# Decoder layer: the router's products turned round, half of the channel rows made on TensorE, weight decoding moved later

## What was changed

Gate weights become the stationary operand (9 columns) and 512 tokens the moving one, so a group is 4 products into 9 rows; ScalarE copies the rows to SBUF, TensorE turns them back by 4 small transposes, ScalarE copies them into the logits. The mean's part is folded into the gate weights by VectorE ahead of the products, in place of the two `offset` operations. Of odd groups no xT is loaded: TensorE transposes the 16 blocks of the token rows in float32, and ScalarE copies them to xT's place, four copies of 128x512. The three parts of decoding among the statistics go to the experts' loop, where iterations 1, 2 and 3 get one part each in place of none.

```diff
+        turned_by = lambda g: max(g, 0) // 2 * KH
+        x_turns = [p.psum[:, b, :] for b in (4, 5)]
+        as_rows = [p.psum[0:E1, b, :] for b in (0, 1)]
+        as_tiles = [p.psum[:, b, 0:G * E1].rearrange("p (j e) -> p j e", e=E1) for b in (2, 3)]
+        logT = xg[0:E1, RING - 2, 0:2, :].rearrange("p a h -> p (a h)").rearrange("p (a n) -> p a n", a=2)
...
                     wait(sp, stats_ready, (g - XS + 1) * G)
+                    wait(sp, x_turned, turned_by(g - XS + 1))
                     sp.dma_start(x_ring[:, s, :, :], x_view[:, g * G:(g + 1) * G, :]).then_inc(x_in[s], 16)
-                    wait(sp, logits_done, (g - XS + 1) * G)
-                    sp.dma_start(xT_ring[:, s, :, :], xT_view[:, :, g * N:(g + 1) * N]).then_inc(xT_in[s], 16)
+                    if g % 2:
+                        return
+                    wait(sp, logits_done, g - XS + 1)
+                    sp.dma_start(xT_ring[:, s, :, :], xT_view[:, :, g * N:(g + 1) * N]).then_inc(xT_in[s // 2], 16)
...
-                    dve.wait_ge(logits_done, a.stop)
-                    k(dve.tensor_tensor(offset[:, a, :], wide(mv[:, a, 0], E1),
-                                         col[:, :].unsqueeze(1).to_broadcast([P, w, E1]), ALU.mult))
-                    k(dve.tensor_tensor(u[:, a, :], raw_logits[n][:, :, :], offset[:, a, :], ALU.subtract))
+                    dve.wait_ge(u_ready, a.stop // G)
                     left = u[:, a, 0:E]
...
+                dve.wait_ge(sums_psum, 1)
+                dve.scalar_tensor_tensor(gate_w[:, :, :], col_sums.unsqueeze(1).to_broadcast([P, KH, E1]), -1.0 / H,
+                                         gate_w[:, :, :], ALU.mult, ALU.add).then_inc(gate_ready, 1)
                 statistics(0)
                 scale_factors()
-                dve.wait_ge(sums_psum, 1)
-                dve.tensor_copy(col[:, :], col_sums).then_inc(summed_cols, 1)
                 statistics(1)
                 dve.wait_ge(w_in, 32)
                 dec.split(dve, kdec, 0, 2 * z.I)
                 statistics(2)
-                dec.gate_up(dve, kdec, 0, 0)
                 statistics(3)
-                dec.gate_up(dve, kdec, 0, 1)
                 statistics(4)
-                dec.gate_up(dve, kdec, 0, 2)
                 statistics(5)
                 dve.wait_ge(const, N_CONST)
-                dve.wait_ge(summed_cols, 1)
                 squares_of(0)
                 choose(0)
...
-                chunks = [lambda n=n, part=part: gate_up_weights(n, part) for n in range(1, KH) for part in range(3)]
-                quota = {-2: 1, -1: 1, 0: 1, 1: 0, 2: 0, 3: 0, 4: 2, 5: 2, 6: 2}
+                chunks = [lambda n=n, part=part: gate_up_weights(n, part) for n in range(KH) for part in range(3)]
+                quota = {-2: 1, -1: 1, 0: 1, 1: 1, 2: 1, 3: 1, 4: 2, 5: 2, 6: 2}
...
-                root_of(0)
+                def rows_of_logits(g):
+                    act.wait_ge(logits_done, g + 1)
+                    wait(act, turned, g - 1)
+                    act.activation(logT[:, g % 2, :], as_rows[g % 2], ACT.Copy).then_inc(rows_copied, 1)
+
+                def tiles_of_logits(g):
+                    act.wait_ge(turned, g + 1)
+                    act.activation(u[:, g * G:(g + 1) * G, :], as_tiles[g % 2], ACT.Copy).then_inc(u_ready, 1)
+
+                def turns_of_x(g):
+                    wait(act, logits_done, g - XS + 1)
+                    for k in range(KH):
+                        act.wait_ge(x_turned, turned_by(g) + k + 1)
+                        act.activation(xT_ring[:, g % XS, k, :], x_turns[k % 2], ACT.Copy).then_inc(x_made, 1)
+
+                act.wait_ge(const, 2)
+                for g in range(R):
+                    if g % 2:
+                        turns_of_x(g)
+                    rows_of_logits(g)
+                    if g > 0:
+                        tiles_of_logits(g - 1)
+                    if g * G == CHUNKS[1][0]:
+                        root_of(0)
+                tiles_of_logits(R - 1)
                 root_of(1)
                 act.wait_ge(stats_ready, NT)
-                act.wait_ge(logits_done, NT)
+                act.wait_ge(logits_done, R)
...
+                def turn_x(g, k):
+                    n = turned_by(g) + k
+                    if k == 0:
+                        pe.wait_ge(x_in[g % XS], 16 * (g // XS + 1))
+                    wait(pe, x_made, n - 1)
+                    for j in range(G):
+                        mm = pe.transpose(x_turns[k % 2][:, j * P:(j + 1) * P], x_ring[:, g % XS, j, k * P:(k + 1) * P],
+                                          p.idf[:, :])
+                    mm.then_inc(x_turned, 1)
+
                 def logits(g):
-                    pe.wait_ge(xT_in[g % XS], 16 * (g // XS + 1))
+                    if g % 2 == 0:
+                        pe.wait_ge(xT_in[g % XS // 2], 16 * (g // XS + 1))
+                    wait(pe, rows_copied, g - 1)
+                    for k in range(KH):
+                        if g % 2:
+                            if k == 0:
+                                turn_x(g, 0)
+                            if k < KH - 1:
+                                turn_x(g, k + 1)
+                            pe.wait_ge(x_made, turned_by(g) + k + 1)
+                        mm = pe.matmul(as_rows[g % 2], gate_w[:, k, :], xT_ring[:, g % XS, k, :], start=(k == 0),
+                                       stop=(k == KH - 1))
+                    mm.then_inc(logits_done, 1)
+
+                def turn(g):
+                    pe.wait_ge(rows_copied, g + 1)
+                    wait(pe, u_ready, g - 1)
                     for j in range(G):
-                        n = 0 if g * G + j < CHUNKS[0][1] else 1
-                        target = raw_logits[n][:, g * G + j - CHUNKS[n][0], :]
-                        for k in range(KH):
-                            mm = pe.matmul(target, xT_ring[:, g % XS, k, j * P:(j + 1) * P],
-                                           gate_w[:, k, :], start=(k == 0), stop=(k == KH - 1))
-                        mm.then_inc(logits_done, 1)
+                        mm = pe.transpose(as_tiles[g % 2][:, j, :], logT[:, g % 2, j * P:(j + 1) * P], p.idf[0:E1, 0:E1])
+                    mm.then_inc(turned, 1)
...
+                pe.wait_ge(gate_ready, 2)
                 for g in range(R):
                     logits(g)
+                    if g > 0:
+                        turn(g - 1)
+                turn(R - 1)
```

More of the change, by code:

```diff
@@ L261, in build_mixture @@
         u = sb("logits", [P, NT, E1], F32)
-        offset = gain_down[:, :, :].rearrange("p a f -> p (a f)")[:, 0:NT * E1].rearrange("p (n e) -> p n e", e=E1)
         mask = sb("mask", [P, E, NT], BF16)
@@ L284, in build_mixture @@
         gate_n = sb("gate_n", [P, KH], F32)
-        col = sb("col_sums", [P, E1], F32)
         scales = sb("scales", [P, KH * 2 * z.I // P + z.KI * KH], F16)
         smax = sb("smax", [P, 8, 2], F32)
-        x_in, xT_in = [sem(f"mix_x_in{s}") for s in range(XS)], [sem(f"xT_in{s}") for s in range(XS)]
+        x_in, xT_in = [sem(f"mix_x_in{s}") for s in range(XS)], [sem(f"xT_in{s}") for s in range(XS // 2)]
         w_in, small_in, gate_ready = p.w_in, sem("small_in"), sem("gate_ready")
         made, maxed, step, const = sem("made"), sem("maxed"), sem("step"), sem("const")
-        sums_psum, summed_cols, logits_done = sem("sums_psum"), sem("col_sums_out"), sem("logits_done")
+        x_turned, x_made = sem("x_turned"), sem("x_made")
+        sums_psum, logits_done, rows_copied, turned, u_ready = (
+            sem("sums_psum"), sem("logits_done"), sem("logit_rows_copied"), sem("logits_turned"), sem("u_ready"))
         stats_ready, aggregated, squares_ready, roots_ready = (
@@ L314, in build_mixture @@
         bank = lambda b: p.psum[:, b, :]
-        raw_logits = [p.psum[:, b, 0:(a[1] - a[0]) * E1].rearrange("p (n e) -> p n e", e=E1) for a, b in zip(CHUNKS, (7, 5))]
+        turned_by = lambda g: max(g, 0) // 2 * KH
[3 more added lines that the diff above has]
+        logT = xg[0:E1, RING - 2, 0:2, :].rearrange("p a h -> p (a h)").rearrange("p (a n) -> p a n", a=2)
         col_sums = p.psum[:, 6, 0:E1]
@@ L368, in _ @@
                 sp.wait_ge(stats_ready, NT)
-                sp.wait_ge(logits_done, NT)
+                sp.wait_ge(logits_done, R)
                 for m in range(3, sets.FRONT):
@@ L881, in _ @@
                 pe.matmul(through, onesb[:, :], flat, start=True, stop=True).then_inc(counted, 1)
-                pe.wait_ge(summed_cols, 1)
                 sets.pe_total(pe, 0, set_total(0))
```

## What the kernel has to compute

```python
# x, ctx: (16, 256, 512) f32; layernorm before each of three blocks, each added to x
def attn(x):                    # mixture of 8 experts, ternary weights
    shared = mlp(x, shared weights) * sigmoid(x @ W_shared_gate)
    xn = rmsnorm(x, gate_norm_w)
    probs = softmax(xn @ W_gate)                 # 4096 tokens, 8 experts
    topw, topi = top_k(probs, 2)
    # each expert takes its first C = 384 tokens, in order of the tokens
    xg = x[dispatch]; out = mlp(xg, Wg[e], Wd[e], Ng[e], Nd[e])
    return scatter_add(wslot * out) + shared
x = x + attn(layernorm(x))
x = x + wkv(decay, first, layernorm(x), ctx)     # a scan over 256 steps
x = x + ffn(layernorm(x))       # fp4 weights: 512 -> 2 * 1408 -> 512, then rms norm
```

## Baseline

| | |
|---|---|
| median of 3 | 1214.29 us (1213.68 to 1214.71) |
| profiled execution, its own time | 1212.25 us |
| its span in the profile | 1210.5 us |
| busy in the span | PE 79%, DVE 67%, ACT 48%, POOL 26% |
| router's products, L811 | 256, from 12.44 us to 67.2 us |
| experts' loop | about 110 us to 250 us |

### One profiled run, no edit

How to read it: one execution, slowest core, us unless ns; L and a number is a source line. 1 busy time by engine, 2 the same in 40 slices (tenths; PEclk the granted TensorE clock), 3 DMA queues, 4 the chain that set the end, 5 groups by cost and what they waited for, 6 DMA issues and landing times.

```text
span 1210.5 us, 13483 instructions
## 1 busy us (share of the span) xinstructions
PE 952.3 (79%) x4572; PEld 491.3 (41%) x4572; DVE 810.7 (67%) x1491; ACT 579.5 (48%) x962; POOL 310.9 (26%) x288
## 2 busy tenths in 40 slices
PE   6931555513324899989989998998999899999997
PEld 6931332201212444434444443444444345444443
DVE  5698876737898678597667858766785864843111
ACT  0056798544444654545465454546445434542220
POOL 2005654102302133123213312321331232121120
PEclk9999777756656999999999999999999999999999
DMA  9982653261201001200020020002001001000000
GB/s 332 386 187 89 234 171 108 79 226 37 85 18 35 18 18 43 99 9 7 28 79 1 11 86 10 1 27 79 1 18 44 9 1 53 18 1 27 9 1 35
DMA packets 50388, 82.28 MB, mean 68 GB/s; under 512 B 13909, under 2 KB 15061, under 8 KB 50320
## 3 DMA queue, kind: packets, MB, share of 16 engines
q1 hardware_dynamic: 42512, 68.78, 17.0%
q0 software_dynamic: 7808, 12.64, 3.6%
HBM read 77.15 MB, written 14.71 MB: 76 GB/s over the span
## 4 chain that ended last, share of the span: by engine, by line
PE 28%; DVE 23%; ACT 15%; issue 11%; POOL 1%; DMA 1%; DVEq 0%; ACTq 0%; POOLq 0%; SPq 0%
PE psum L1572 5%; PE psum L1571 5%; PE psum L1570 5%; DVE hidden L1175 4%; PE psum L1554 3%; PE psum L1557 3%; PE psum L1555 3%; PE psum L1590 2%; ACT L1399 2%; DVE sum_v L1134 2%; ACT silu L1399 2%; ACT inverse L1382 2%; DVE shared_u L1192 2%; ACT L1382 1%; DVE shared_factors L1199 1%
## 5 line engine op out<-in xcount | busy, mean ns | idle before, releaser
L1554 PE MATMUL psum<-xh,w_gu_h 128*128 128x512 f16 x704 | 270.6, 384 | 47.1 <-DVE hidden L1175 37.9
L1555 PE MATMUL psum<-xlo,w_gu_h 128*128 128x512 f16 x704 | 270.8, 385 | 0.0
L1074 POOL TENSOR_TENSOR hidden_l<-hidden,hidden_h 128x512 f16<-128x512 f32 x88 | 114.6, 1302 | 393.6 <-ACT hidden_h L1403 393.6
L1557 PE MATMUL psum<-xh,w_gu_l 128*128 128x512 f16 x704 | 185.2, 386 | 0.0
L1175 DVE SCALAR_TENSOR_TENSOR hidden<-psum,kd,silu 128x512 f32<-128x512 f32 x88 | 65.5, 744 | 156.8 <-ACT silu L1399 156.8
L1403 ACT ACTIVATE hidden_h<-hidden 128x512 f16<-128x512 f32 x88 | 55.5, 630 | 198.6 <-DVE hidden L1175 198.6
L1570 PE MATMUL psum<-w_d,hidden_h 128*128 128x512 f16 x352 | 133.4, 379 | 0.0
L1571 PE MATMUL psum<-w_d,hidden_h 128*128 128x512 bf16 x352 | 133.4, 379 | 0.0
L1572 PE MATMUL psum<-w_d,hidden_l 128*128 128x512 f16 x352 | 133.4, 379 | 0.0
L1554 PEld LDWEIGHTS psum<-xh,w_gu_h 128*128 128x128 f16 x704 | 69.5, 99 | 138.8 <-DVE hidden L1175 49.8
L1557 PEld LDWEIGHTS psum<-xh,w_gu_l 128*128 128x128 bf16 x704 | 70.1, 100 | 86.9 <-issue 6.6
(11 more groups left out here) (297 smaller groups left out, 1651.4 us busy)
## 6 DMA issues: line engine op xcount, KB each, us to landing
arena<-in_x SPq DMA_DIRECT2D x8, 1024.0 KB, 14.6
arena<-in_xT SPq DMA_DIRECT2D x8, 1024.0 KB, 14.5
x_ring<-in_x SPq DMA_DIRECT2D x8, 1024.0 KB, 5.6
vT<-in_ctx SPq DMA_DIRECT2D x32, 256.0 KB, 2.7
out<-hidden SPq DMA_DIRECT2D x32, 256.0 KB, 2.0
slot_rows<-arena SPq DMA_DIRECT2D x8, 768.0 KB, 3.7
w_d<-in_Wd SPq DMA_DIRECT2D x6, 512.0 KB, 13.4
w_d<-in_Wg SPq DMA_DIRECT2D x2, 1024.0 KB, 11.1
```

The source lines that it names most:

```text
L1074: pool.tensor_tensor(hl[:, j, :], h[:, j % 2, :], hh[:, j, :], ALU.subtract).then_inc(hl_ready, 1)
L1554: pe.matmul(bank(2 * b + n), p.w_gu_h[:, k, a], xh[:, k, :], start=(k == 0), stop=False)
L1555: pe.matmul(bank(2 * b + n), p.w_gu_h[:, k, a], xlo[:, k, :], start=False, stop=False)
L1557: mm = pe.matmul(bank(2 * b + n), p.w_gu_l[:, k, a], xh[:, k, :], start=False, stop=(k == KH - 1))
```

## Measured

Run time stayed within half a per cent, down by 0.32%.

The changed kernel takes 1210.05 us (median of 20 runs, 1207.31 to 1214.62) against 1213.72 us (20 runs, 1211.45 to 1217.73). The ratio is 0.9968, 95% interval 0.9958 to 0.9977, so 3.9 us less. The profiled execution took 1208.03 us, its span is 1206.3 us (before 1212.25 and 1210.5 us); both are quicker than their medians, by 2.0 and 1.5 us.

A forecast was written before the change was run, and what follows sets the result against it. The prediction took the router's first six groups of logits as the bound: choosing at 48 to 53 us against 53.7, offset operations gone, 0 to 1.5 us charged for decoding. Gain 1 to 7 us, so 1208.5 us, range 1203 to 1215.5.

The forecast's parts named there:

- the start of choosing sets what follows: Router: VectorE starts choosing at 53.66 us, once six groups of logits are there; that moment sets everything behind.
- The price of a group: Router, TensorE: an even group's 4 products take 3.4 us instead of 6.85; an odd group takes 6 to 7.2 us.
- A pair: Router: an even and an odd group with 8 small transposes take 10.2 to 12.2 us, against 13.7.
- Gain 1 to 7 us, nearer the upper end: Whole kernel: earlier choosing and the dropped offset operations (0.8 and 0.5 us) save 1 to 7 us, nearer 7.
- The sum: Router, start of choosing: 12.4 + 31 to 36 (three pairs) + 3.4 (even group) + 1.2 (two copies) = 48 to 53 us.
- The moved decoding: Experts' loop, iterations 1 to 3: some 6.6 us of VectorE work moves in, mostly in waits; charged 0 to 1.5 us.
- the way to a slower kernel: Odd groups: TensorE waits for ScalarE's copies, clock falls, pairs take some 18 us; about 1233 us; chance of slower 0.12.
- The load doesn't bind: Router, DMA: the load is 4 MB (11 us) less and does not set the pace.

## Review

### Why the prediction was right, and where it was off

**The main cause.** TensorE makes the logits in less time, mainly because it now runs at 2.4 GHz for most of the router, where the old form kept it at 1.2 GHz throughout. An instruction of the new form (512 moving columns) took 0.85 us at the lower level and 0.43 us at the upper; one of the old form (128 stationary columns to load) took 0.214 us. A group is 8 of the new or 32 of the old, so at the lower level it costs 6.8 us in either form, and at the upper the new one takes 3.6 us. The transposes for the odd groups use up about half of that gain, and the logits of the first 24 tiles are there at 51.96 us instead of 53.66 us. VectorE saves the mean's correction as well, 0.84 us ahead of its first reduction and 0.6 us behind it, so the experts' loop (VectorE's first decoding in it) begins at 116.38 us instead of 119.56 us. With the new router alone, and the decoding where it was, the kernel took 0.9977 of the time before (0.9966 to 0.9987), 2.8 us less. Moving the decoding alone gave 0.9987 (0.9978 to 0.9996), 1.6 us.

**That the start of choosing sets what follows: right.** VectorE was said to have hardly a gap from the first reduction over the logits to the experts. With the logits of group 5 turned ahead of group 6's products choosing started 3.1 us sooner, at 48.85 us, the span fell by 3.2 us and the time from 0.9968 to 0.9943 of before. From the first reduction to the loop it was 64.4 to 64.5 us in each of the five kernels traced with the new router, and from the loop's last decoding to the end 971.7 to 972.9 us in all eight kernels. Only the loop between them varies by more.

**The price of a group: right in its number, by luck.** An even group was put at 3.4 us and took 3.60 us, but two errors cancel in it. The 0.214 us for 128 columns was stretched to 0.86 us for 512 and charged once for each of the 4 products, where the trace has two instructions for each; at that rate a group takes 6.8 us, as long as before. And 0.214 us was the price at the lower clock level, where the profile's 1.00 had been taken at its word. The clock, which the forecast took as unchanged, gave the factor of two that the count had given away. A 128x128 float32 transpose took 9.6 / 64 = 0.15 us by busy time, inside the 0.12 to 0.2 us of the forecast. A pair was put at 10.2 to 12.2 us and took 10.5 us from the second one on. Choosing was forecast between 48 and 53 us and began at 51.96.

**"Gain 1 to 7 us, nearer the upper end": the term that was mis-sized.** The router gave 2.8 us. By the forecast's own terms (53.7 us less 48 to 53, and 1.3 us for the correction) it was 2 to 7 us, so its lower end should have read 2 before the charge for the decoding. The sum started at 12.4 us with every pair alike. In fact the products began at 13.08 us, behind the new folding of the mean into the gate weights, which waits for the column sums, and the first pair took 13.5 us, 3 us more than the others. Group 0 took 5.75 us because its instructions came 0.85 us apart until the clock rose at 17.4 us. ScalarE's table load of 1.28 us, which the sum had put at nothing, stood ahead of its first copy, where TensorE waited 1.47 us. An estimate: without these 3 us the router would have given nearly 6 us.

**The moved decoding: right that it is hidden, wrong in its sign.** It was charged 0 to 1.5 us and gave 1.6 us. Taking it away from the statistics is not what gives it: with those parts cut to 8 columns and nothing added to the loop the kernel was not faster (1.0009, 1.0000 to 1.0018). With the parts in iterations 1 to 3 the loop is shorter. From the start of its first decoding to the end of its last it took 116.9 to 118.0 us in the five kernels with parts there (117.0 us in the changed kernel, 117.8 us with the decoding moved alone), and 118.6, 119.4 and 121.5 us in the three without (the one before, the new router alone, the one with the decoding cut). Each is one trace, and the three with the same loop code differ by 2.9 us among themselves. Some iterations differ by more than a microsecond with the twelve products of 128x512 in them, which took 5.28 us at the lower granted clock and about 4.1 us in others. But over the whole loop these products took 37.5 us in the changed kernel and 35.7 us before, so the clock alone doesn't explain it. By what path VectorE's extra work shortens the loop stays open.

**The clock: the way to a slower kernel was half seen.** It was feared that the odd groups, waiting for ScalarE's copies, would let the clock fall. They didn't: the clock rose at 17.4 us and the products of groups 1 to 7 came 0.43 us apart. What was missed is that the kernel before already ran its router at the lower level. The Trainium skill, "TensorE: Matmul & The Clock Gate", Part 1 (What's actually happening), says that the throttled state is the default and that activity releases it. Group 0 agrees in that its products ran at half pace until about 17 us. But keeping TensorE at work for 7.66 us ahead of the router did not spare group 0 the half pace, because the clock, risen at 5.7 us, fell again at 12.5 us as group 0 began. Why the old form never brought the clock up in 54.8 us of unbroken work is not shown; no run changed that alone.

**"The load doesn't bind": right.** It would have, had it stayed whole. With every group's channel rows loaded and none made on TensorE, TensorE waited 1.48 us or more for the load in five groups, and the logits were there at 53.97 us, 2.0 us later than with half of the rows made on the chip and 0.3 us later than before. The old router thus stood close to two limits, and the change had to move both.

### What to carry to other kernels

Find the first moment that all later work hangs on and price the change up to that moment only; then look at what stands behind it in the same queue for no need. Here 3.6 us of products for a later group stood ahead of the turning that released VectorE, and swapping them was worth about as much as the new router (1.8 to 3 us against 2.8 us). When TensorE and the DMA engines are both full in a stage, taking the load off one of them gives little: a form with half the products' time and a full load brought the logits no sooner (53.97 against 53.66 us).

Count the instructions of a product before scaling its price. Here the count would have shown, before the edit, that at one clock level the two forms of the product cost the same. And check the recorded clock by the spacing of one form of instruction at two moments.

### What the runs showed of the hardware that was not expected

The granted clock that the profile shows ahead of its first recorded change can be wrong. In the changed kernel it is 1.00 from the start, yet up to the first entry, a rise at 17.4 us, instructions with 512 moving columns came 0.85 us apart and from then on 0.43 us. With TensorE busy beforehand the same spacing of 0.85 us stood beside a recorded 0.50, as the list of changes had begun earlier, at 5.7 us. In the kernel before it begins at 121.2 us, with a rise, and instructions of one form (48 moving columns, bf16) took 215 ns there at a recorded 1.00 and 215 ns in the changed kernel at a recorded 0.50.

A float32 instruction with 128 stationary and 9 moving columns follows the clock as well. In the kernel before TensorE's weight loads were busy for as long as its products (41.30 of 41.30 us). Eight such instructions took 1.85 us as TensorE's first work and 1.06 us after 7.66 us of other products, when the clock had risen. The old router made 256 of them in 54.8 us, 0.214 us each, which is the pace of the lower level, and kept TensorE busy for all of it without the clock ever rising. So the new form gained by the clock and not by its fewer instructions: 32 of the old or 8 of the new take 6.8 us at the lower level. At the upper level too the two forms would be close, by an estimate from those eight: 32 times 0.13 us is 4.2 us at most, against 3.60 us.

A change of a few microseconds in a pipeline of engines like this loop is not passed on exactly: with the same loop code and the same entry the profiled loop took 118.6 us in one kernel (before) and 121.5 us in another (the decoding cut). Differences below 2 us need many timed runs, not one pair of traces.
